# A graph layer: the exponentials written to PSUM as well, and read from there by the message products

## What was changed

ScalarE takes the exponential of `df` twice: first into columns 256 to 383 of the PSUM bank `psC`, then, as before, into the ring. The message products read their second operand from the PSUM copy. TensorE waits, at the first product of a batch, for the ring's copy under a semaphore of its own.

```diff
-        ... eprep_done ex_done
+        ... eprep_done ex_done den_put
...
             def main(b, u, g):
+                if g == 0:
+                    pe.wait_ge(S["den_put"], b + 1)
                 if g % 2 == 0:
                     pe.wait_ge(S["msg_ready"], b * BH + g // 2 + 1)
...
                 act.wait_ge(S["eprep_done"], b + 1)
-                s.activation(ring[u][:, :, D:ROW], df[:], ACT.Exp).then_inc(S["ex_done"], 1)
+                s.activation(psC[:, 256:256 + BT * H].rearrange("p (t h) -> p t h", h=H), df[:], ACT.Exp).then_inc(S["ex_done"], 1)
+                s.activation(ring[u][:, :, D:ROW], df[:], ACT.Exp).then_inc(S["den_put"], 1)
...
                     q = slice(4 * i, 4 * i + 4)
-                    d.tensor_tensor(messages(u, q), messages(u, q), ring[u][:, q, D:ROW].unsqueeze(3).broadcast_to([128, 4, H, C]), ALU.mult).then_inc(S["msg_ready"], 1)
+                    d.tensor_tensor(messages(u, q), messages(u, q),
+                                    psC[:, 256 + 4 * i * H:256 + 4 * (i + 1) * H].rearrange("p (t h) -> p t h", h=H).unsqueeze(3).broadcast_to([128, 4, H, C]),
+                                    ALU.mult).then_inc(S["msg_ready"], 1)
```

More of the change, by code:

```diff
@@ L712, in edges_and_mix @@
         M1 = ps(ctx, "pB_M1")
-        names = """asc_ready main_done asT_done ad_summed scans_done sT_done zz_ready al_ready flags_ready eprep_done ex_done
+        names = """asc_ready main_done asT_done ad_summed scans_done sT_done zz_ready al_ready flags_ready eprep_done ex_done den_put
             msg_ready part_saved part_added cn_done place_steps nodes_ready apart_ready ohT_ready w1_saved h_turned ad_staged adE_done
```

## What the kernel has to compute

```python
h = (x @ W).reshape(n, H, C)
a_src = jnp.sum(h * att_src, axis=-1)
a_dst = jnp.sum(h * att_dst, axis=-1)
alpha = jax.nn.leaky_relu(a_src[src] + a_dst[dst], NEG_SLOPE)
amax = jax.ops.segment_max(alpha, dst, num_segments=n)
ex = jnp.exp(alpha - amax[dst])
denom = jax.ops.segment_sum(ex, dst, num_segments=n)
coef = ex / (denom[dst] + 1e-16)
msg = h[src] * coef[:, :, None]
out = jax.ops.segment_sum(msg, dst, num_segments=n)
```

## The kernel as it stood

| what | us |
|---|---|
| time before, median of 3 runs | 3213.14 |
| lowest, highest | 3212.09, 3226.57 |
| the profiled execution | 3220.16 |
| its span | 3218.5 |

### One profiled run, no edit

How to read it: one execution, slowest core, us unless ns; L and a number is a source line. 1 busy time by engine, 2 the same in 40 slices (tenths; PEclk the granted TensorE clock), 3 DMA queues, 4 the chain that set the end, 5 groups by cost and what they waited for, 6 DMA issues and landing times. The chain is left out here.

```text
span 3218.5 us, 61021 instructions
## 1 busy us (share of the span) xinstructions
PE 2258.4 (70%) x10014; PEld 1595.9 (50%) x10014; DVE 2124.3 (66%) x4721; ACT 1614.8 (50%) x4890; POOL 2156.8 (67%) x2148
## 2 busy tenths in 40 slices
PE   2777366776776767777677766776667666488879
PEld 1444145554554545555555545554555454355558
DVE  2666467666766767667666767676666766588834
ACT  1344155655555655556555655555555555156600
POOL 4544277777777777777777777777777777367700
PEclk8899578888889888888878888888888887699979
DMA  8433265556565666556556665566566656233217
GB/s 182 132 104 104 57 138 129 130 132 138 130 135 130 137 135 133 127 132 135 129 130 133 134 131 131 129 134 133 126 132 135 137 126 122 72 105 103 80 50 205
DMA packets 414866, 403.61 MB, mean 125 GB/s; under 512 B 166836, under 2 KB 357546, under 8 KB 414463
## 3 DMA queue, kind: packets, MB, share of 16 engines
q0 software_dynamic: 83728, 239.39, 34.1%
q1 hardware_dynamic: 311230, 138.06, 17.6%
q10 hardware_dynamic: 19630, 23.82, 2.3%
HBM read 342.68 MB, written 58.35 MB: 125 GB/s over the span
## 5 line engine op out<-in xcount | busy, mean ns | idle before, releaser
L799 POOL DMA_INDIRECT ring<-h_tab,recb x1664 | 1788.9, 1075 | 622.5 <-issue 483.9
L841 PE MATMUL pB_P<-ring,oh 128*126 128x273 f32 x3328 | 1076.5, 475 | 363.7 <-DVE ring L1144 363.7
L841 PEld LDWEIGHTS pB_P<-ring,oh 128*126 128x126 f32 x3328 | 735.1, 231 | 591.4 <-issue 388.9
L1144 DVE TENSOR_TENSOR ring<-ring 128x1024 f32<-128x1024 f32 x416 | 499.3, 1221 | 173.6 <-ACT ring L1006 167.9
L962 ACT ACTIVATE part<-pB_P 126x273 f32<-126x273 f32 x832 | 327.3, 397 | 453.9 <-PE pB_P L841 449.8
L1082 DVE TENSOR_TENSOR acc<-acc,part 125x273 f32 x836 | 370.5, 443 | 182.5 <-DVE acc L1082 101.7
L947 ACT ACTIVATE away<-dstb,nodes 125x256 bf16<-125x256 int16 x832 | 352.6, 495 | 15.9 <-DMA dstb<-dsti_d 15.9
L1069 DVE TENSOR_TENSOR oh<-iota_d,dloc 128x504 f32<-128x504 f32 x416 | 280.9, 676 | 0.0
L952 ACT ACTIVATE ohT<-away,epsc 125x1024 bf16<-125x1024 bf16 x208 | 236.5, 1137 | 0.1
L870 PE MATMUL pB_C<-ident,scb 64*128 64x64 f32 x208 | 46.0, 305 | 155.4 <-DVE scb L1116 155.4
L935 ACT ACTIVATE nodes<-wbneg 125x8 f32 (+1 forms) x104 | 21.7, 209 | 247.8 <-issue 247.8
(11 more groups left out here) (361 smaller groups left out, 3951.4 us busy)
## 6 DMA issues: line engine op xcount, KB each, us to landing
dstb<-dsti_d SPq DMA_DIRECT2D x832, 62.5 KB
ring<-h_tab,recb POOLq DMA_INDIRECT x1664
recb<-rec SPq DMA_DIRECT2D x832, 4.0 KB
penb<-pen SPq DMA_DIRECT2D x832, 8.0 KB
swT_d<-swT ACTq DMA_DIRECT2D x50, 250.0 KB, 2.5
swT<-swT_d SPq DMA_DIRECT2D x50, 250.0 KB, 3.0
node_d<-srow SPq DMA_DIRECT2D x50, 132.8 KB
ownc<-node_d SPq DMA_DIRECT2D x50, 132.8 KB
```

Source lines behind the costliest of these rows:

```text
L799: pool.indirect_dma_start(out=ring[u][:, g * T + t, 0:ROW], out_offset=None, in_=h_tab[:, :], in_offset=bass.IndirectOffsetOnAxis(ap=recs[ ...
L841: last = t_.matmul(psP[BANK[g]][0:P1, 0:MW], oh[u][:, g * T + t, :], ring[u][:, g * T + t, :], start=(t == 0), stop=(t == T - 1))
L1144: d.tensor_tensor(messages(u, q), messages(u, q), ring[u][:, q, D:ROW].unsqueeze(3).broadcast_to([128, 4, H, C]), ALU.mult).then_inc(S["ms ...
```

## Measured

Faster: a run takes 2.5% less time than it did.

The changed kernel takes 3132.72 us (median of 4 runs, 3129.19 to 3141.47); the kernel before, on the same chips, 3212.61 us (3208.74 to 3226.57). The ratio is 0.9748, with a 95% interval of 0.9712 to 0.9783: about 80 us faster. The span of the profiled execution fell from 3218.5 to 3139.8 us.

The account below looks back on a forecast made before the run. GpSimd's gathers were taken to bound the edge stage. A gain of 117 us less prices of 16 and 12 us gave 89 us, 3213 - 89 = 3124 us; the forecast named 3128 us, range 3070 to 3200 us.

Parts of the forecast that it names:

- the gather queue on GpSimd: Stage over the edges: 1,664 gathers, busy 1788.9 us with 622.5 us of idle before them, fill the whole stage.
- The chain behind the queue: Stage over the edges: VectorE, TensorE, ScalarE come next as the limit after GpSimd's gathers; no time was given.
- the 208 us: GpSimd's gathers: excess of 1664 x 0.125 us over the undisturbed 0.95 us, mostly beside message products reading two SBUF operands.
- 150 to 190 us of GpSimd's time back: GpSimd's gathers: some 150 to 190 us less work once the products' second operand is in PSUM.
- 117 us by way of the gather waits: ScalarE's waits for gathered rows, 153.0 us in total: 26 x 4.5 = 117 us less at the end.
- little more than half: GpSimd's expected saving of 150 to 190 us: little more than half of it can reach the end.
- 4.5 us for each four batches: ScalarE's wait of 6.40 us: about 4 us is real delay; 4 to 5 us gained per four batches.
- The price of a second exponential: ScalarE: one more exponential of 0.30 us per batch, 31 us over 104 batches, half on the path, about 16 us.
- the wait cost nothing: TensorE's new wait: costs nothing, since the second exponential ends well before the first product does (1.2 us).
- The price of reading PSUM: VectorE's message products: 0.03 us more for each of 416 reading PSUM, 12 us.

## Review

### Why the prediction was right in its total, and where its terms were not

The main cause of the 80 us is this: a message product on VectorE that read both operands from SBUF held up the GpSimd gathers that started during it, and with the second operand in PSUM it does not. With the copy of the exponentials moved from PSUM to an SBUF tile, and nothing else changed, the kernel took 3216.3 us against 3212.1 us before, and a mean gather 1079 ns against 1000 ns with PSUM. With two of the four products of each batch reading PSUM and the other two SBUF, 158 gathers that started in the first two lost 0.3 us in all, and 126 in the other two lost 62.1 us (over 500 to 2500 us of the trace). The gather itself reads its row numbers from an SBUF tile.

The Trainium skill states this in "SBUF — State Buffer", section "Who interferes with whom": a VectorE instruction with two SBUF inputs contends with a GpSimd instruction that reads SBUF, and one with at most one SBUF input, outside the two-port modes, does not. The traces agree: over 500 to 2500 us, 202 gathers that started in a product lost 82.6 us before the change, and 307 of them 0.4 us after it.

Point by point:

- **What bounds the stage.** The prediction held that the gather queue on GpSimd does. Right: with half of the gathers left out, the unchanged kernel fell from 3212 to 3134 us, though its gathers were still drawn out (1100 ns in the mean); that run also moved fewer rows by DMA, which it does not tell apart. The chain behind the queue, which the prediction named as next, stood only some 78 us lower, and that capped the gain.
- **What causes the excess.** The prediction put the 208 us by which the gathers exceed their plain 0.95 us mostly to the products, and expected 150 to 190 us of GpSimd's time back. The cause was right and the size was not: 1788.9 - 1664.1 = 125 us came back. This is the first step that failed. The one-hot compares also have two operands in SBUF; over 500 to 2500 us they cost 51.7 us of 184.1 us before and 52.8 us of 81.8 us after, and the products had only 82.6 us of the 184.1 us. The additions to the accumulator, with both operands in SBUF too, had 33.1 us before and 11.2 us after, as fewer gathers met them: that part of the relief came without having been counted on. The prediction looked at the gather beside the pair of products and took it for the whole.
- **What reaches the end.** It took 117 us by way of the gather waits. Measured: with half of the gathers left out in both kernels, the change still gained 16 us, so about 80 - 16 = 64 us came through the queue, if the two ways add up. That is half of the 125 us that the gathers' busy time fell by, and a little over half of the 153 - 40 = 113 us that the waits for gathered rows fell by. The prediction had said "little more than half" of the 150 to 190 us, but its 4.5 us for each four batches came to 117 us, over 60% of them and about three quarters of the 153 us. This term was the most oversized one, by some 53 us.
- **The price of a second exponential.** It took 16 us, half of 104 x 0.30 us. Without the second exponential, and without TensorE's wait for it, the kernel took 3131.2 us against 3132.7 us: nothing that the runs can tell, as those of the changed kernel spread over 12 us. So the wait cost nothing, as predicted, and the exponential next to nothing. It seems to lie in idle time of ScalarE: before it saves the sums it idled 452.6 us with the second exponential and 478.3 us without. Nor is the full price 31 us: from the kernel before to the changed one ScalarE's busy time rose from 1614.8 to 1635.5 us, 21 us.
- **The price of reading PSUM.** It took 12 us from a small operation (0.29 us against 0.26 us). The products went from 1221 to 1216 ns, 2 us less in all. A difference seen in a 128-element operation did not carry over to one of 1,024 elements.
- **What it did not see.** The exponential into PSUM takes 0.26 us and lets VectorE start sooner: its idle time before the products fell from 167.9 to 160.2 us. That may be part of the 16 us that stay with half of the gathers, where the same idle time fell from 173.5 to 166.5 us; the rest of them is not explained.

So the sum of 117 - 16 - 12 = 89 us stood close to the measured 80 us because a gain that was too large by some 50 us met two prices, 28 us together, of which nearly nothing was there, and a gain of some 16 us that was not in it. The mechanism was right, the closeness of the total was luck. The sum gave 3213 - 89 = 3124 us, while the forecast named 3128 us without a reason for the 4 us between them; measured were 3132.7 us.

### What to carry to other kernels

Where GpSimd's gathers or other GpSimd work set the pace, look in the timeline at the VectorE instruction that runs when a drawn-out GpSimd instruction starts. If it is one with two SBUF operands, moving one operand to PSUM can free GpSimd at no cost to VectorE (here 1216 ns against 1221 ns), even if another engine must write that operand twice, provided that engine has idle time there. Before sizing the gain, count all VectorE instructions of that kind by how often a gather starts in them, and find the next limit (here about 3118 us, with half of the gathers): relief towards it brings less and less: with two of the four products reading PSUM the ratio was 0.979, with all four 0.9748.

### What the runs showed of the hardware that was not expected

- A gather that starts while VectorE runs an instruction with two SBUF operands ends about 0.81 us after that instruction's end, and does not wait for the next such instruction: 1526.59 - 1525.78, 1531.25 - 1530.43 and 1521.62 - 1520.80 us, for a product, a one-hot compare and, in the changed kernel, a one-hot compare again. So a long VectorE instruction costs a gather at most a little less than its own length (the longest gather took 2.01 us, the plain one 0.95 us, the product 1.22 us), however many follow it.
- Which of the two comes first decides, and within hundredths of a microsecond: in the kernel before, over 500 to 2500 us, the 7 gathers that started from 0.14 us before to 0.04 us after the first product of a pair took 0.94 to 0.95 us, and the 17 that started 0.05 to 0.07 us after it took 1.97 to 2.00 us.
- ScalarE's exponential of 128x128 elements from SBUF took 257 ns into a PSUM bank, 292 ns into a packed SBUF tile and 300 ns into the strided columns of the ring.
- A VectorE product of 1,024 fp32 elements took 1216 ns in the mean with one operand broadcast from PSUM and 1221 ns with both in SBUF.
